# Reordering the opening of a fused layer-norm and graph-message kernel

### Which function is being tuned?

```python
h = maximum(layernorm(x), 0)              # no affine part
msg = relu(h[src] + edge_attr)            # 25000 x 128
agg = segment_sum(msg, dst, 100000)
t = relu(((1 + eps) * h + agg) @ W1 + b1)
out = x + t @ W2 + b2
```

### Which lines change?

The change keeps every computation and reorders it. SP loads blocks 4 to 7 only after the gathers of group 1. DVE takes the statistics of blocks 0 and 1 ahead of those of group 0, finishes the message sum of group 1 ahead of the statistics of blocks 4 to 7, and in step 0 does sel and m_lo of pairs 0 and 1 (before: steps 2 and 4) and the statistics of blocks 8 to 11 (before: step 5). ACT normalises block 4 before its steps and blocks 5, 6 and 7 at steps 0, 1 and 5, converts m_hi of pair 1 at step 1, and takes the roots of batch 0 at step 7, behind copy_h of blocks 0 to 2 (before: step 3). On POOL, in all steps of the kernel, normalise_edges stands in front of relative; one gather of group 2 and one of group 3 move behind a norm.

```diff
@@ -65,7 +65,7 @@
 B2_LAG = 9
 
 
-NORMED = 4
+NORMED = 5
 GATHER_LEAD = 3
 Z_LAG = 5
 SUM_LAG = 7
@@ -403,6 +403,8 @@
             for half in range(2):
                 sp.wait_ge(xs_gathered[0][half], 32)
             load_attr(1, 1)
+            for half in range(2):
+                sp.wait_ge(xs_gathered[1][half], 32)
             load_x(sp, 0, 4)
             load_x(sp, 0, 6)
             load_attr(2, 2)
@@ -587,10 +589,14 @@
                 if isinstance(i, int) and i * U + c == 0:
                     relative(0, 1)
                     normalise_early(2)
+                    relative(0, 3)
+                    gather_ahead(0, 2)
                 run_edges(gather_ahead, i, c, -GATHER_LEAD)
-                if (c - RELATIVE_LAG) % 2 == 1 and not (isinstance(i, int) and i * U + c == 0):
+                run_edges(normalise_edges, i, c, Z_LAG)
+                if isinstance(i, int) and i * U + c in (6, 8):
+                    relative(0, c - 1)
+                if (c - RELATIVE_LAG) % 2 == 1 and not (isinstance(i, int) and i * U + c < 8):
                     run_product(relative, i, c, RELATIVE_LAG)
-                run_edges(normalise_edges, i, c, Z_LAG)
 
             pool.wait_ge(s_ind, 16)
             for g in range(2):
@@ -598,13 +604,12 @@
                     gather(g, 0, j)
             normalise_early(0)
             gather(2, 0, 0)
-            gather(2, 0, 1)
             normalise_early(1)
-            gather(2, 0, 2)
-            gather(2, 0, 3)
+            for j in range(1, TILES):
+                gather(2, 0, j)
             iota(offs[:], [[1, TILES], [TILES, WP]])
             iota(g_col_t[:], [[1, 128]]).then_inc(s_pool, 1)
-            for c in range(GATHER_LEAD):
+            for c in range(GATHER_LEAD - 1):
                 gather_ahead(0, c)
 
             def in_any_order():
@@ -722,6 +727,14 @@
                                                in0=cut_psum(q, n).rearrange("p (q e) -> p q e", q=n)[:, :, EC],
                                                op0=ALU.mult, op1=ALU.add)
             last.then_inc(s_pos, 1)
+
+            def early_nodes(blocks):
+                for c in blocks:
+                    last = node_stats(0, c)
+                    if c % BATCH == BATCH - 1:
+                        last.then_inc(s_early, 1)
+
+            early_nodes((0, 1))
             early_edge_stats(0)
             dve.wait_ge(s_posT, 1)
             link(ve.tensor_copy(row[:], ps_a[0:1, 0:STARTS]))
@@ -736,12 +749,6 @@
             ve.scalar_tensor_tensor(out=flag[:], in0=low[:, 0:1], scalar=WIN_EDGES + 0.5, in1=low[:, 1:2],
                                     op0=ALU.is_gt, op1=ALU.add).then_inc(s_flag, 1)
 
-            def early_nodes(blocks):
-                for c in blocks:
-                    last = node_stats(0, c)
-                    if c % BATCH == BATCH - 1:
-                        last.then_inc(s_early, 1)
-
             def split_b2():
                 dve.wait_ge(s_prm, 64)
                 link(ve.tensor_copy(b2_part[:, 0, :], b2_sb[:, 0, :]))
@@ -755,17 +762,16 @@
                 ve.scalar_tensor_tensor(out=b2_mix[:], in0=b2_sb[:, 2, :], scalar=b2_mask[:, 2:3], in1=b2_mix[:],
                                         op0=ALU.mult, op1=ALU.add).then_inc(s_b2, 1)
 
-            early_nodes((0, 1, 2, 3))
+            early_nodes((2, 3))
             early_edge_stats(1)
             early_sum(0)
             early_edge_scales(1)
             early_scales(0)
-            early_nodes((4, 5))
             early_sum(1)
-            early_nodes((6, 7))
+            early_nodes((4, 5, 6, 7))
+            early_scales(1)
             early_edge_stats(2)
             early_edge_scales(2)
-            early_scales(1)
 
             def rows_stats(i, c):
 
@@ -840,13 +846,16 @@
                                  x_t[:, c, :, :].rearrange("p j f -> p (j f)"), ALU.add).then_inc(o_ready, 1)
 
             def step(i, c):
-                if isinstance(i, int) and i * U + c == 1:
+                if isinstance(i, int) and i * U + c == 0:
+                    select(0, 1)
+                    edge_low(0, 1)
                     early_sum(2)
+                    select(0, 3)
+                    edge_low(0, 3)
+                    early_nodes((8, 9, 10, 11))
                 if isinstance(i, int) and i * U + c == 3:
                     split_b2()
                 if isinstance(i, int) and i * U + c == 5:
-                    early_nodes((8, 9, 10, 11))
-                if isinstance(i, int) and i * U + c == 7:
                     early_scales(2)
                 run(rows_stats, i, c)
                 run_product(add, i, c, ADD_LAG)
@@ -854,11 +863,12 @@
                 if batch_ended:
                     run(reciprocals, i, c, 1)
                 run_product(add_b2, i, c, B2_LAG)
-                if (c - SELECT_LAG) % 2 == 1:
+                selected = isinstance(i, int) and i * U + c < 5
+                if (c - SELECT_LAG) % 2 == 1 and not selected:
                     run_product(select, i, c, SELECT_LAG)
                 if batch_ended:
                     run(node_factor, i, c, 1)
-                if (c - LOW_LAG) % 2 == 1:
+                if (c - LOW_LAG) % 2 == 1 and not selected:
                     run_product(edge_low, i, c, LOW_LAG)
                 if batch_ended:
                     run(offsets, i, c, 1)
@@ -1030,8 +1040,9 @@
             for c in range(3):
                 normalise(0, c)
             early_nodes(1)
+            normalise(0, 3)
             early_edge_std(2)
-            normalise(0, 3)
+            normalise(0, 4)
 
             def spread_b2():
                 act.wait_ge(s_prm, 64)
@@ -1039,27 +1050,38 @@
                 sc.activation(b2_rows[:, :, :], b2_mix[:, :].unsqueeze(1).broadcast_to([128, TILES, D]),
                               ACT.Copy).then_inc(s_der, 1)
 
+            NORMED_AT = {0: 5, 1: 6, 5: 7, 8: 8, 9: 9, 10: 10, 11: 11}
+
             def step(i, c):
                 if isinstance(i, int) and i == 0 and c % 2 == 0 and 4 <= c < U - X_EARLY + 4:
                     load_x(act, 0, X_EARLY + c - 4)
                 if isinstance(i, int) and i * U + c == 6:
                     spread_b2()
-                if isinstance(i, int) and i * U + c == 7:
-                    early_nodes(2)
+                opening = isinstance(i, int) and i * U + c < EARLY + NORM_LAG
+                if opening and c in (0, 1):
+                    edge_high(0, 2 * c + 1)
                 if (c - STORE_LAG) % 2 == 0:
                     run_product(store, i, c, STORE_LAG)
 
                     if not (isinstance(i, int) and i * U + c < STORE_LAG):
                         run(lambda i, c: load_x(act, i, c), i, c, STORE_LAG - U)
                 run_product(copy_h, i, c, COPY_LAG)
-                if not (isinstance(i, int) and i * U + c - NORM_LAG < 0):
-                    run_product(normalise, i, c, NORM_LAG)
-                if c % BATCH == BATCH - 1:
+                if opening and c in NORMED_AT:
+                    normalise(0, NORMED_AT[c])
+                if not opening:
+                    run(normalise, i, c, NORM_LAG)
+                if c % BATCH == BATCH - 1 and not (opening and c < 8):
                     run(deviations, i, c)
                 run_product(bias_relu, i, c, RELU_LAG)
-                if isinstance(i, int) and i * U + c in (6, 8):
-                    edge_high(0, c - 1)
-                if (c - HIGH_LAG) % 2 == 1 and not (isinstance(i, int) and i * U + c in (5, 7)):
+                if opening and c == 6:
+                    early_nodes(2)
+                if opening and c == 7:
+                    deviations(0, 3)
+                    edge_high(0, 5)
+                if opening and c == 8:
+                    edge_high(0, 7)
+                    deviations(0, 7)
+                if (c - HIGH_LAG) % 2 == 1 and not (opening and c < 8):
                     run_product(edge_high, i, c, HIGH_LAG)
 
             def in_any_order():
```

### What does the profiler show before the change?

The page is one execution under the profiler, slowest core; times in us unless marked ns, Lnnn a source line. Parts: engine busy times, 40 slices in busy tenths (PEclk is TensorE's granted clock), DMA queues, the critical chain, the costliest instruction groups (busy, mean ns, idle before and its releaser), DMA issues.

```text
span 609.8 us, 15624 instructions
## 1 busy us (share of the span) xinstructions
PE 564.7 (93%) x3585; PEld 456.3 (75%) x3631; DVE 553.7 (91%) x1423; ACT 565.3 (93%) x1332; POOL 336.8 (55%) x571
## 2 busy tenths in 40 slices
PE   1069889999999999999999999999999999999997
PEld 0047668888788788788788788788788788788785
DVE  5686999999999999999999999999999999998874
ACT  1558799999999999999999999999999999999993
POOL 7756767646556556556576556556556556521100
PEclk9999999999999999999999999999999999999999
DMA  6665999998999889899889899899899899885424
GB/s 187 184 228 179 307 292 301 301 285 301 291 274 320 278 272 309 285 279 317 260 271 328 275 278 311 275 277 319 274 278 318 266 282 326 270 265 187 135 104 150
DMA packets 123885, 162.22 MB, mean 266 GB/s; under 512 B 19987, under 2 KB 58128, under 8 KB 123852
## 3 DMA queue, kind: packets, MB, share of 16 engines
q10 hardware_dynamic: 53122, 99.67, 48.9%
q1 hardware_dynamic: 64458, 49.32, 27.2%
q0 software_dynamic: 6272, 12.86, 6.9%
HBM read 97.39 MB, written 64.40 MB: 265 GB/s over the span
## 4 chain that ended last, share of the span: by engine, by line
PE 84%; DMA 4%; POOL 3%; DVE 2%; issue 2%; ACT 2%; SPq 1%; ACTq 0%; POOLq 0%; DVEq 0%
PE ps_o L1143 28%; PE ps_u L1131 27%; PE ps_h L1124 15%; PE ps_h L1116 13%; POOL xs_t L526 2%; PE ps_o L1139 2%; DMA msgs<-z_t 1%; ACT h_t L988 1%; DMA v_t<-msgs 1%; POOL z_t L543 1%; DMA xs_t<-in_x,ind_t 1%; DVE stats L651 1%; DMA ind_t<-in_indices 1%; DVE o_t L839 1%; DVE z_t L688 0%
## 5 line engine op out<-in xcount | busy, mean ns | idle before, releaser
L988 ACT ACTIVATE h_t<-x_t,nbias,rstd 128x128 f32<-128x128 f32 x784 | 388.8, 829 | 1.7 <-DVE nbias L661 1.3
L1143 PEld LDWEIGHTS ps_o<-w_sb,uT 128*128 128x128 f32 x1568 | 205.1, 191 | 80.6 <-issue 65.8
L526 POOL DMA_INDIRECT xs_t<-in_x,ind_t x196 | 201.6, 1029 | 51.8 <-issue 48.3
L1131 PE MATMUL ps_u<-hT,w_sb 128*128 128x512 f32 x392 | 208.0, 612 | 7.8 <-ACT hT L1001 7.8
L1143 PE MATMUL ps_o<-w_sb,uT 128*128 128x128 f32 x1568 | 206.5, 275 | 2.4
L1006 ACT ACTIVATE uT<-ps_u,b_sb 128x512 f32<-128x512 f32 x196 | 199.5, 1018 | 2.0 <-PE ps_u L1131 1.9
L1001 ACT ACTIVATE hT<-ps_h 128x512 f32<-128x512 f32 x196 | 182.1, 929 | 4.7 <-PE ps_h L1124 3.5
L839 DVE TENSOR_TENSOR o_t<-ps_o,x_t 128x512 f32<-128x512 f32 x196 | 133.6, 682 | 30.9 <-PE ps_o L1143 29.0
L651 DVE BATCH_NORM_STATS2 stats<-x_t 128x6 f32<-128x256 f32 x392 | 147.6, 419 | 0.0
L1116 PE MATMUL ps_h<-ident,h_t 128*128 128x128 f32 x784 | 119.0, 275 | 16.4 <-issue 16.4
L1124 PE MATMUL ps_h<-sel,m_hi 128*128 128x344 f32 (+1 forms) x392 | 125.4, 334 | 6.1 <-DVE m_lo L811 6.1
(11 more groups left out here) (82 smaller groups left out, 208.3 us busy)
## 6 DMA issues: line engine op xcount, KB each, us to landing
out<-o_t ACTq DMA_DIRECT2D x97, 512.0 KB, 3.5
x_t<-in_x ACTq DMA_DIRECT2D x91, 512.0 KB, 6.0
v_t<-msgs SPq DMA_DIRECT2D x294, 66.0 KB
msgs<-z_t SPq DMA_DIRECT2D x48, 264.0 KB
ea_t<-in_edge_attr SPq DMA_DIRECT2D x48, 256.0 KB
xs_t<-in_x,ind_t POOLq DMA_INDIRECT x196, 4.3
x_t<-in_x SPq DMA_DIRECT2D x6, 512.0 KB, 4.8
ind_t<-in_indices SPq DMA_DIRECT2D x43, 4.0 KB, 5.5
```

The source lines that it names most:

```text
L526: pool.indirect_dma_start(out=xs_t[:, slot, j, :], out_offset=None, in_=x, in_offset=bass.IndirectOffsetOnAxis(ap=ind_t[:, slot, 0, j:j + ...
L988: last = sc.activation(h_t[:, c % H_SLOTS, j, :], x_t[:, c, j, :], ACT.Relu, bias=nbias[:, k, o + j:o + j + 1], scale=rstd[:, k, o + j:o + ...
L1131: te.matmul(ps_u[c % 2][:], w1_sb[:], hT[:, c % 4, :], start=True, stop=True).then_inc(psu_ready, 1)
L1143: last = te.matmul(ps[:, 128 * j:128 * j + 128], uT[:, c % 4, 128 * j:128 * j + 128], w2_sb[:], start=(j == 0 and not b2_by_pe(i, c)), sto ...
```

### How long did it take before?

| | us |
|---|---|
| median of 3 runs | 610.74 (609.01 to 611.61) |
| profiled execution, its own time | 611.5 |
| span of its trace | 609.8 |
| busy: PE / ACT / DVE / POOL | 564.7 / 565.3 / 553.7 / 336.8 |

### Did it help?

The kernel needs nearly the same time, 0.42% more.

The changed kernel takes 614.16 us (median of 7 runs, 612.7 to 614.84), the kernel before 611.69 us beside it: a ratio of 1.0042, 95% interval 1.0025 to 1.0059. It is slower by 2.5 us, 0.4%, where 4.3 us less had been forecast. Its profiled execution took 614.37 us, with a span of 612.7 us against 609.8 us.

A forecast was written before the change was run, and what follows sets the result against it. PE and ACT fill the steady stretch, so only idle time in the opening counts. Three shortened waits on one pipeline are not added; the smallest, 3.8 to 4.7 us, taken as 4.3, gives 606.4 us (603.0 to 610.5).

The forecast's parts named there:

- the smallest term: Opening: smallest of three savings on one pipeline, taken as the whole gain: 3.8 to 4.7 us, 4.3 us taken.
- three waits that shrink: Opening: PE for m_lo 6.1 us, ACT before the roots of batch 0 8.19, POOL for messages of pair 2 4.72.
- a little less: DVE in step 0: waiting for blocks 8 to 11 ahead of the b2 split lowers the gain slightly.
- the way to the other side: Statistics of blocks 8 to 11 hold DVE, b2 split, ACT, first messages until late loads land, 3.5 us; 614.2 us, 0.08.
- the ring: Follow-up theory: DVE holds the b2 split, ACT thus the roots of batch 0, DVE and POOL thus group 3's edges.

### Why was the prediction wrong?

The main cause: in the changed kernel DVE does the statistics of blocks 8 to 11 ahead of the b2 split (its preparation of the second bias, which ACT waits for before it copies block 1), and ACT has the square roots that the edges of group 3 need, the roots of batch 0, behind the first copies. The statistics took DVE from 33.90 to 37.10 us, only 0.36 us of it waiting for a load, and the split ended at 39.6 us instead of 35.9; ACT stood 4.37 us for it; the roots came at 43.57 us instead of 37.66; DVE's message sum of group 3 at 50.41 us instead of 48.34. With the b2 split alone put ahead of those statistics the roots came at 39.83, the sum at 46.70 us, and the kernel took 610.6 us, 0.9987 of the kernel before, against 1.0042 for the changed kernel.

- That the steady stretch has nothing to win back and only the opening counts: right. From 100 to 580 us TensorE was busy 477.78 of 480 us before and 480.00 after, and the 3.0 us by which block 16 starts late on it are the 2.9 us of the span.
- That m_lo of the first pair of blocks, for which TensorE waits, could end at 30.0 us, 3.8 us earlier: right in kind. It ended at 30.85, since DVE also builds the selection matrix (1.05 us) ahead of it, which the sum left out; the second block began 2.9 us sooner. This gain was used up by block 3.
- That the roots of batch 0, moved behind the copies, would free ACT from 8.19 us of idle time in front of them: the step that failed first. ACT then stood 4.37 us in front of the copy instead, and the roots feed DVE's reciprocals, and these the norm of group 3 on POOL. The roots came 5.9 us later, and DVE stood 3.77 us for them.
- That the norm of group 3 would start up to 4.7 us sooner once it stood ahead of rel (POOL's step on the messages of a pair): failed by the same delay. It started at 44.58 us instead of 44.65. Its price was not seen: the change also moves rel of pair 2 from POOL's step 4 to step 6, so that rel came 5.1 us later, at 47.87, and TensorE stood 2.31 us for pair 2. With rel put back ahead of the norms within the steps the changed kernel took 612.75 us, 1.0017 of the kernel before. The swap within the steps is good by itself: alone in the kernel before it took 609.85 us, a ratio of 0.9984 (0.997 to 0.9997).
- That the gain is that of the smallest term, since they lie on one pipeline: this counted three waits that shrink, and none that grow. (The smallest of the three terms is 3.8 us; the 4.3 that was taken lies between it and the 4.7 of the norm.) The wait that the statistics ahead of the b2 split would make was put at "a little less". The prediction also named it as the way to the other side, with 614.2 us and a chance of 0.08, and 614.16 us was measured. Half of that way is what happened: DVE held the split, and through it ACT, 3.7 us beyond the old order. The other half is not: the loads of these blocks went out at 29.53 us as before (29.52), the first messages were not held (their m_lo ended 2.9 us sooner), and with the loads of blocks 4 to 7 put back early DVE did not wait for blocks 8 to 11 at all and the kernel was as slow, 614.1 us. So the way was in part right, and the agreement in time is luck. The chance was far too low: the rows before gave 2.75 us for these statistics, and the split, which had ended at 35.9 us, had 4 us to spare only because ACT stood in front of the roots until 37.66. Once the roots were moved behind, ACT was ready for the split at 35.3 us, and nothing was to spare.
- What 4.3 us would have needed besides: with the b2 split first only 0.1% was gained, since the messages of pair 2 land near 42.7 us, as in the kernel before. TensorE ran ahead and then stood 4.12 us for pair 2. In between, ACT, now earlier, had issued the loads of blocks 12 to 15 at about 31 and 32 us instead of 38, beside the store of group 2. With rel of pair 2 ahead of the norm and these loads held back too, the gap from that store to the next message loads fell from 7.8 to 3.3 us and the kernel took 609.09 us, a ratio of 0.9971 (0.9951 to 0.9992). How much of that is due to the loads stays open: without holding them the ratio was 0.998 (0.9959 to 1.0002).

What stays open besides: the loss went with the b2 split moved, but the late rel of pair 2 carried it on to TensorE. Whether rel of pair 2 put ahead of the norm of group 3 would have been enough, with the b2 split left behind the statistics, was not run.

### What carries over to other kernels?

When a reordering fills an idle wait, follow what the moved instruction feeds before counting the wait as won: on engines that run in order, an operation moved behind another inherits all that the other waits for, and two such moves on two engines can close a ring. Count in the sum the waits that grow: add up the running time of all that now stands in front of an operation that another engine waits for, here 2.75 us of statistics in front of the split. Do not count on the old slack: the split had 4 us to spare only while ACT was held elsewhere, by the very wait that the change removed. And an engine that gets ahead issues its loads sooner: look for the small store or load on the critical chain that they will run beside.

### What did the runs show of the hardware?

TensorE's granted clock fell where TensorE stood still. In the changed kernel it stood 4.28 us up to 40.87 us, and the granted clock from 41 to 45 us was 0.50, the 1.2 GHz level, with two up matmuls in 2.08 us; with the b2 split first it stood 4.12 us up to 45.98 and then took 1.98 us for two of them, at a granted clock of 0.52 from 47 to 51 us, and 1.02 us later at the full 2.4 GHz (1.00 from 51 to 55 us). The Trainium skill, "TensorE: Matmul & The Clock Gate", section "What's actually happening", says that the clock is gated to half when TensorE has been idle; these two stretches agree. The low clock was part of the ring: ACT waited 0.90 us, ahead of the roots of batch 0, for the up matmuls that took 2.08 us, and with the b2 split first, where the same ones took 1.13 us, it did not wait for them. The record does not tell all: in the kernel before, two up matmuls took 2.08 us at 38.90 us while the granted clock from 37 to 41 us is shown as 1.00.

A message store of 264 KB took longest beside the loads, of 512 KB each, that ACT issues for blocks 12 to 15. From the issue of group 2's store to that of the message loads that wait for it there were 3.3 us (32.54 to 35.82) with the loads of blocks 12 to 15 held back, and 7.8 us (32.48 to 40.26) in the kernel that differs in these loads alone. In the other kernels it was 4.5 and 5.2 us where ACT issued these loads only after that (5.2 in the kernel before, 32.01 to 37.23), and 5.9 to 7.6 us where it issued them at 30.7 to 33.3 us (7.5 in the changed kernel, 32.51 to 39.98). These are single profiles.
